# Tokenizer of a vision tower: constants in fewer, longer transfers, diagonals by one product, one tap on ScalarE, pointwise products half by half

**Trace summary.** The page is one execution under the profiler, slowest core; times in us unless marked ns, Lnnn a source line. Parts: engine busy times, 40 slices in busy tenths (PEclk is TensorE's granted clock), DMA queues, the critical chain, the costliest instruction groups (busy, mean ns, idle before and its releaser), DMA issues.

```text
span 238.4 us, 4702 instructions; the slowest of 8 cores (235.2 to 238.4 us)
## 1 busy us (share of the span) xinstructions
PE 220.6 (93%) x1895; PEld 170.5 (72%) x1895; DVE 118.8 (50%) x339; ACT 97.7 (41%) x192; POOL 56.1 (24%) x76
## 2 busy tenths in 40 slices
PE   7689899889999999999999989889999989899794
PEld 3478568366868699999675748785867668579693
DVE  1683874933396441221527349786062352554633
ACT  2613234446247550011344357776163405562113
POOL 5796790620000220029473400000000001000000
PEclk9999999999979999999999999999999999999998
DMA  5999999996300095299799167000000000000000
GB/s 100 246 244 217 343 307 337 337 328 233 102 0 3 19 355 158 65 264 292 217 235 288 37 160 290 0 0 3 0 0 1 4 0 3 0 0 3 0 3 13
DMA packets 9622, 31.03 MB, mean 130 GB/s; under 512 B 1744, under 2 KB 3100, under 8 KB 9248
## 3 DMA queue, kind: packets, MB, share of 16 engines
q1 hardware_dynamic: 9456, 30.14, 43.4%
q10 hardware_dynamic: 144, 0.59, 0.8%
HBM read 30.64 MB, written 0.08 MB: 129 GB/s over the span
## 4 chain that ended last, share of the span: by engine, by line
PE 72%; DVE 15%; DMA 4%; ACT 3%; issue 2%; SPq 1%; DVEq 0%; ACTq 0%
PE ps L1162 10%; PE ps L1209 7%; PE ps L186 7%; PE ps L1196 5%; PE ps L1428 5%; DMA early<-in_pl_w 4%; PE ps L1448 4%; PE ps L824 3%; PE ps L585 3%; PE ps L1417 2%; DVE early L405 2%; PE ps L1418 2%; PE ps L816 2%; PE ps L864 2%; PE ps L1385 2%
## 5 line engine op out<-in xcount | busy, mean ns | idle before, releaser
L186 PE MATMUL ps<-idle 128*128 128x512 bf16 x169 | 44.2, 391 | 1.3 <-POOL idle L1741 1.3
L186 PEld LDWEIGHTS ps<-idle 128*128 128x128 bf16 x169 | 16.7, 101 | 16.6 <-issue 2.5
L181 ACT ACT_TABLE_LOAD x21 | 26.9, 1283 | 1.1 <-PEq L1969 0.7
L1162 PE MATMUL ps<-xm,big_w 128*128 128x102 f32 (+1 forms) x192 | 23.4, 271 | 0.0
L1229 ACT ACTIVATE early<-ps 128x408 f32<-128x408 f32 (+2 forms) x18 | 7.6, 422 | 38.1 <-PE ps L1196 30.4
L1162 PEld LDWEIGHTS ps<-xm,big_w 128*128 128x128 f32 (+1 forms) x192 | 21.6, 182 | 1.1 <-ACT xm L520 0.3
L1288 DVE TENSOR_TENSOR ht<-early,ps 128x408 f32<-128x408 f32 (+2 forms) x18 | 8.5, 471 | 27.2 <-ACT early L1229 19.5
L1209 PE MATMUL ps<-big_w,ht 128*128 128x192 f32 (+1 forms) x96 | 18.4, 331 | 1.3 <-DVE ht L1288 1.3
L1209 PEld LDWEIGHTS ps<-big_w,ht 128*128 128x128 f32 (+1 forms) x96 | 15.3, 190 | 1.6 <-DVE ht L1288 1.6
L1767 POOL MEMSET early<- 128x384 f32 x1 | 0.4, 418 | 63.5 <-DVE xn L510 63.5
L387 POOL TENSOR_SCALAR early<-ident,vec 96x96 f32<-96x96 f32 x27 | 14.2, 543 | 3.7 <-DMA ident<-in_ident 3.7
(11 more groups left out here) (257 smaller groups left out, 420.5 us busy)
## 6 DMA issues: line engine op xcount, KB each, us to landing
big_w<-in_m_up SPq DMA_DIRECT2D x8, 768.0 KB, 18.9
big_w<-in_soft_w SPq DMA_DIRECT2D x8, 576.0 KB
big_w<-in_m_down SPq DMA_DIRECT2D x8, 384.0 KB, 20.8
big_w<-in_m_up SPq DMA_DIRECT2D x8, 288.0 KB, 6.7
attn_w<-in_a_qk SPq DMA_DIRECT2D x1, 1152.0 KB, 7.0
big_w<-in_m_down SPq DMA_DIRECT2D x8, 144.0 KB, 8.4
attn_w<-in_m_shared_up SPq DMA_DIRECT2D x1, 1152.0 KB, 9.0
attn_w<-in_a_qk SPq DMA_DIRECT2D x1, 960.0 KB, 16.2
```

The lines of the kernel that those rows point to most:

```text
L181: act.activation(warm[:, c:c + 1], eps[:, :], fn)
L186: pe.matmul(ps[:, bank, :], idle[:, 0:128], idle, start=True, stop=True)
L1162: m = pe.matmul(ps[0:rows_, 2 * (e % 2) + w, NT * m4:NT * m4 + NT], up[:, w, rows_ * m4:rows_ * m4 + rows_], tok(xm[:, 0, :])[:, :, 0:T], ...
```

**Timings so far.**

- time, median of 3: 239.06 us (237.93 to 239.15)
- the profiled execution: its own time: 240.32 us
- its span on the slowest core (cores 235.2 to 238.4): 238.4 us
- busy in the span: PE 220.6, DVE 118.8, ACT 97.7, POOL 56.1 us
- chain that ended last, by engine: PE 72%, DVE 15%, DMA 4%, ACT 3%

**Reference program.**

```python
def dwconv(x, wd, wp, bp):
    y = conv(x, wd, pad=((1, 1), (1, 1)), groups=x.shape[1])   # 3x3 depthwise
    return conv(y, wp, bp)                                     # 1x1 pointwise

loc = conv(x, pl_w, pl_b, stride=16)
loc = dwconv(gelu(loc), pl_dw, pl_pw, pl_pwb)
g = wavelet_packet(x)
g = gelu(conv(g, pg_w1, pg_b1))
g = gelu(dwconv(g, pg_dw, pg_pw, pg_pwb))
glob = conv(g, pg_w2, pg_b2)
gate = 0.5 * (jnp.tanh(alpha) + 1.0)
h = (1.0 - gate) * loc + gate * glob
h = relu(dwconv(h, f1_dw, f1_pw, f1_pwb))
h = relu(dwconv(h, f2_dw, f2_pw, f2_pwb))
h = dwconv(loc + h, f3_dw, f3_pw, f3_pwb)
t = layernorm(h as tokens) * ln_g + ln_b
# the RWKV block that follows
xk = x * time_mix_k + xx * (1.0 - time_mix_k)     # xx: x of the token before; xv, xr alike
k = jnp.einsum('btc,oc->bto', xk, Wk)             # v, r alike
```

**Patch.** Eight of the constants are laid out differently: the Haar matrix becomes extra columns of the patches, and identity, vectors, live mask, input bias, router weights and causal mask become one tensor `consts`, loaded behind `pg_w1`. `w_kvro` moves ahead of `rows`. Each set of nine diagonals is one product of two broadcast views, f2's now on GpSimd. The first odd tap (tap 1) of each convolution is computed by ScalarE. The pointwise products run input half 1 first, and wait for VectorE's half 0 only then. The patch products are split around depthwise pg. The tokenizer's fillers go from (3, 3, 3, 2, 3, 1) to ones. GpSimd's RWKV weights take six tensor products in place of twelve scalar ones.

```diff
-    "start": 8, "haar": 6, "tokenizer": (3, 3, 3, 2, 3, 1),
+    "start": 8, "haar": 6, "tokenizer": (1, 1, 1, 1, 1, 1),
...
+        def tap(name, half, n):
+            return taps_of(name, half)[:, n:n + 1]
+        def make_diagonals(eng, name):
+            return eng.tensor_tensor(diagonal[CONVS.index(name)], ident[0:DH, 0:DH].unsqueeze(1).to_broadcast([DH, 9, DH]),
+                                     taps_of(name, 1).unsqueeze(2).to_broadcast([DH, 9, DH]), ALU.mult)
+        OUT_HALVES = [(0, 1), (1, 0), (1, 0), (0, 1), (1, 0)]
...
+            def patch_products(part):
+                pe.wait_ge(S[f"pl_loaded{part}"], 16)
+                for oh in range(2):
+                    for k in range(3 * part, 3 * part + 3):
+                        m = pe.matmul(ps[0:DH, oh, 0:NC], pl_w[:, k, oh * DH:oh * DH + DH], patches[:, k, :],
+                                      start=k == 0, stop=k == 5)
+                    if part == 1:
+                        m.then_inc(S["conv_mm"], 1)
...
-            for part in range(2):
-                pe.wait_ge(S[f"pl_loaded{part}"], 16)
...
+            patch_products(0)
...
-                for oh in range(2):
-                    for k in range(2):
+                for k in (1, 0):
+                    if conv is not None:
+                        pe.wait_ge(S[("dw_done", "dw_ev")[k]], conv + 1)
+                    for oh in OUT_HALVES[i]:
                         m = pe.matmul(ps[0:DH, bank + oh, 0:NC], pw[:, i, k, oh * DH:oh * DH + DH], src[:, k, :],
-                                      start=k == 0, stop=k == 1)
-                    m.then_inc(S["pw_mm"], 1)
+                                      start=k == 1, stop=k == 0)
+                        if k == 0:
+                            m.then_inc(S["pw_mm"], 1)
...
             depthwise("pg")
+            patch_products(1)
             pe.wait_ge(S["pw_loaded0"], 16)
-            convolved(0)
-            pointwise(0)
+            pointwise(0, 0)
+            stay_warm(pe, WARM["tokenizer"][0], 4)
             pe.wait_ge(S["conv_ev"], 4)
             depthwise("pl")
-            convolved(1)
-            pointwise(1)
+            stay_warm(pe, WARM["tokenizer"][1], 4)
+            pointwise(1, 1)
...
-            pe.wait_ge(S["img_mixed"], 2)
+            pe.wait_ge(S["img_mixed"], 1)
             depthwise("f1")
...
+            def begin_odd_taps(i):
+                if i > 0:
+                    act.wait_ge(S["dw_done"], i)
+                name = CONVS[i]
+                act.activation(spread(odd_taps), window(CONV[name][0], 0, 0, 1), ACT.Copy, scale=tap(name, 0, 1))\
+                    .then_inc(S["odd_begun"], 1)
...
             convolved(2, dwo[0][:, 1, :])
-            act.wait_ge(S["consts_loaded"], 16 * NCONST)
+            act.wait_ge(S["consts_loaded"], 16 * 4)
             act.activation(ln_scale[:, :], row("ln_g"), ACT.Copy, scale=live[:, 0:1])
...
+            act.wait_ge(S["pw_ev"], 7)
+            begin_odd_taps(3)
             convolved(3, dwo[1][:, 1, :])
+            act.wait_ge(S["img_mixed"], 4)
+            begin_odd_taps(4)
             act.wait_ge(S["zeroed"], 3)
+            load_table(act, ACT.Sqrt)
             act.wait_ge(S["dw_mm"], 5)
...
-                for tap in range(9):
-                    dy, dx = divmod(tap, 3)
...
-                    if tap < 2:
+                for t in (0, 2, 3, 4, 5, 6, 7, 8):
+                    x = window(img, 0, *divmod(t, 3))
+                    to = acc[t % 2]
+                    if t == 0:
+                        ins = v.tensor_scalar(to, x, tap(name, 0, t), None, ALU.mult)
                     else:
-                        ins = v.scalar_tensor_tensor(to, x, w, to, ALU.mult, ALU.add)
-                    link(ins, behind=0 if tap == 8 else 1)
+                        if t == 3:
+                            v.wait_ge(S["odd_begun"], CONVS.index(name) + 1)
+                        ins = v.scalar_tensor_tensor(to, x, tap(name, 0, t), to, ALU.mult, ALU.add)
+                    link(ins, behind=0 if t in (0, 8) else 1)
...
+            make_diagonals(v, "pg").then_inc(S["dve_diagonal"], 1)
+            v.wait_ge(S["conv_ev"], 1)
+            conv("pg")
...
-                for half in range(2):
-                    pool.tensor_scalar(w_mix[:, 0, i, half, :], w_kvro[:, i, half, :], col(m, half), None, ALU.mult)
...
+                pool.tensor_tensor(w_mix[:, 0, i, :, :], w_kvro[:, i, :, :], now, ALU.mult)
+                pool.tensor_tensor(w_mix[:, 1, i, :, :], w_kvro[:, i, :, :], past, ALU.mult)\
+                    .then_inc(S["weights_mixed"], 1)
...
-            sp.dma_start(patches, a["patches"]).then_inc(S["patches_loaded"], 16)
-            sp.dma_start(haar, a["haar"]).then_inc(S["haar_loaded"], 16)
-            sp.dma_start(vec[:, :, :], a["vec"]).then_inc(S["vec_loaded"], 16)
-            sp.dma_start(consts[0][0], consts[0][1]).then_inc(S["vec_loaded"], 16)
+            sp.dma_start(patches_and_haar, a["patches"]).then_inc(S["patches_loaded"], 16)
             for m2 in range(2):
                 sp.dma_start(pg_w1[:, m2, :, :], a["pg_w1"][:, m2, :, :]).then_inc(S[f"pg_loaded{m2}"], 16)
+            sp.dma_start(consts[:, :], a["consts"]).then_inc(S["vec_loaded"], 16)
...
+            sp.dma_start(w_kvro, a["w_kvro"]).then_inc(S["kvro_loaded"], 16)
             sp.wait_ge(S["zeroed"], 4)
-            for dst, src, signal in consts[1:]:
-                sp.dma_start(dst, src).then_inc(S[signal], 16)
-            sp.dma_start(w_kvro, a["w_kvro"]).then_inc(S["kvro_loaded"], 16)
+            sp.dma_start(rows[:, :], a["rows"].partition_broadcast(128)).then_inc(S["consts_loaded"], 16)
+            for at in (0, 64):
+                sp.dma_start(clsrow[at:at + 2, :], a["cls"]).then_inc(S["consts_loaded"], 16)
+            sp.dma_start(xt_store[DH:DH + 1, :, 1:1 + NX], a["mark"]).then_inc(S["consts_loaded"], 16)
```

More of the change, by code:

```diff
@@ L52 @@
 NROW = _at
+CONSTS = {}
+_at = 0
+for _n, _w in [("ident", 128), ("vec", 2 * NVEC), ("live", 2), ("inb", 6), ("wrouter", 34), ("cmask", T)]:
+    CONSTS[_n] = (_at, _w)
+    _at += _w
+NCONST = _at
 EARLY = 11136
@@ L120, in vit_tower @@
         ht = sb("ht", 128, 8, NX)
-        ident = sb("ident", 128, 128)
+        consts = sb("consts", 128, NCONST)
         rows = sb("rows", 128, NROW)
-        vec = sb("vec", DH, 2, NVEC)
         clsrow = sb("clsrow", 128, D)
-        live = sb("live", 128, 2)
         ln_scale = sb("ln_scale", 128, D)
         ln_shift = sb("ln_shift", 128, D)
-        inb = sb("inb", 128, 6)
         soft_high = sb("soft_high", 128, SOFT_HIGH)
         soft_high_at = nc.sbuf_base - 4 * SOFT_HIGH
-        wrouter = sb("wrouter", 128, 2, 17)
-        cmask = sb("cmask", 128, T)
         stats = sb("stats", 128, 6)
@@ L141, in vit_tower @@
         idle = sb("idle", 128, 256)[:, :].bitcast(BF16)
+        ident, live, inb, cmask = (cut(consts, CONSTS[n][0], CONSTS[n][1]) for n in ("ident", "live", "inb", "cmask"))
+        vec = cut(consts, CONSTS["vec"][0], 2, NVEC, rows=DH)
+        wrouter = cut(consts, CONSTS["wrouter"][0], 2, 17)
         xt = xt_store[0:DH, :, 1:1 + NX]
@@ L166, in vit_tower @@
         S = {n: sem(n) for n in (
-            "vec_loaded patches_loaded haar_loaded pl_loaded0 pl_loaded1 pg_loaded0 pg_loaded1 pw_loaded0 pw_loaded1 "
+            "vec_loaded patches_loaded pl_loaded0 pl_loaded1 pg_loaded0 pg_loaded1 pw_loaded0 pw_loaded1 "
             "consts_loaded kvro_loaded ffn_loaded zeroed rows_cleared folded "
-            "dve_chain act_chain gate_ready warm_ready lines_ready dve_diagonal pool_diagonal act_diagonal weights_mixed "
+            "dve_chain act_chain gate_ready warm_ready lines_ready dve_diagonal pool_diagonal odd_begun weights_mixed "
             "conv_mm conv_ev haar_mm haar_ev dw_mm dw_ev dw_done pw_mm pw_ev img_mixed f3_mm "
@@ L191, in vit_tower @@
         pg_w1 = cut(early, 1152, 2, 3, D)
-        haar = cut(early, 2304, 128)
-        pw = cut(early, 2816, 6, 2, D, rows=DH)
+        pw = cut(early, 3020, 6, 2, D, rows=DH)
         RB = SIDE * NB
         NC = NP * NB
-        patches = cut(early, 5120, 6, NC)
+        patches_and_haar = cut(early, 2304, 6 * NC + 128)
+        patches, haar = cut(early, 2304, 6, NC), cut(early, 2304 + 6 * NC, 128)
         bands = cut(early, 5708, 2, 3, NC)
@@ L210, in vit_tower @@
                      diagonal[0]]
-        MADE_BY = {"pg": ("dve", 1), "pl": ("pool", 1), "f1": ("pool", 2), "f2": ("act", 1), "f3": ("pool", 3)}
+        MADE_BY = {"pg": ("dve", 1), "pl": ("pool", 1), "f1": ("pool", 2), "f2": ("pool", 3), "f3": ("pool", 4)}
         odd_taps = cut(early, 10772, NC, rows=DH)
@@ L228, in vit_tower, with taps_of @@
                 "f3": (img_a, None)}
+        def taps_of(name, half):
+            return vec[:, half, TAPS[name]:TAPS[name] + 9]
+        def tap(name, half, n):
[4 more added lines that the diff above has]
+        OUT_HALVES = [(0, 1), (1, 0), (1, 0), (0, 1), (1, 0)]
```

(145 more changed lines are left out.)

6 lines of the change are left out of this document (removed).

**Estimate beforehand.** The tokenizer's chain was taken to set the end until about 33 us. Gains of -1.9 at the mixing and -0.45, -0.3, -0.55 at f1, f2, f3 made -3.2; costs of 0.4 and 0.2 left -2.6: 236.4 us, range 234.3 to 238.6.

**Outcome.** The changed kernel takes 248.96 us (246.42 to 249.35), beside 239.11 us (237.93 to 239.33) for the kernel before: a ratio of 1.04, 95% interval 1.0323 to 1.0478. The profiled execution took 249.17 us, its span is 247.3 us on the slowest core.

What follows compares the result with a forecast made beforehand.

Steps and rivals of the forecast that it cites:

- The tokenizer sets the end, and what it gains or loses lasts: Until about 33 us the tokenizer's chain of loads, TensorE products and VectorE taps sets the end; savings there should last.
- The patch weights land 1.0 us earlier, the first half about 11.1 us: Tokenizer loads: one 168 KB transfer replaces short-row transfers, so patch weights land 1.0 us earlier, halves about 11.1 and 13.0.
- TensorE runs without a gap from the first patch half to depthwise pl: Tokenizer: patch halves, depthwise pg and pointwise follow without waits, so depthwise pl comes at 16.2 us instead of 17.97.
- The half-by-half order and fewer fillers leave that gain whole: Tokenizer: the earlier depthwise pl is kept in full, about -1.9 us at the mixing.
- GpSimd's diagonals and mixed weights have slack: GpSimd's diagonals and scaled RWKV weights are not on the path; no cost was priced for them.
- the sum: Whole kernel: -1.9 us at the mixing, f1, f2, f3 -0.45, -0.3, -0.55, together -3.2; less 0.4 and 0.2, net -2.6.
- Each later convolution loses a tap, and f2 stalls: Each loses a 0.23 us VectorE tap and half of 0.59; f2 stalls on ScalarE: f1, f2, f3 -0.45, -0.3, -0.55.
- The load of `rows`, now behind the RWKV weights, costs 0.4 us near 22.7, the pointwise weights 0.2: The 872 KB rows follow w_kvro, arriving near 22.7 us where ScalarE asks at about 22.2: +0.4 us; pointwise weights +0.2.
- The strongest way to slower: Nine fewer fillers drop TensorE to half clock, doubling some 6 us of products: 242.5 us; chance of slower 0.09.

**Why the prediction was wrong.**

**Main cause.** The change made the kernel 9.9 us slower because GpSimd's new two-tensor products hold up VectorE's work one for one, on the tokenizer's path, and TensorE, left waiting with fewer fillers, drops to its lower clock. In the changed kernel a tap of pl took 0.88 us beside RWKV-weight products of 0.84 us, and a tap of pg up to 1.69 beside diagonals of 1.64; taps that nothing held up took 0.31. It is the form of GpSimd's operation and not its length: beside scalar operations of 0.76 to 1.02 us on the same weights pl's taps took 0.31, one of them 0.46. The kernel with GpSimd's operations back in scalar form and with more fillers took 238.04 us; the changed kernel with its waits filled, so that all clocks stayed at 0.983 or more and only the taps were long, 244.06; the change as it is, 248.96. Counted from 239.1 us before, that is -1.1 for the rest of the change, +6.0 for the held-up taps and +4.9 for the clock; the first two of these kernels differ also in their fillers and in who makes f2's diagonals, so the parting is a rough one. The RWKV weights weigh most: with them alone back in scalar form the kernel took 242.28 us, and their products put alone into the kernel before made it 1.9% slower, by some 4.5 us (ratio 1.0189, interval 1.013 to 1.0248). The diagonals' products were not undone alone, so their share stays open.

The Trainium skill, "SBUF — State Buffer", section "Who interferes with whom", says that a VectorE instruction with two SBUF inputs contends with a GpSimd instruction that reads SBUF, and that the pair of ports which the two engines share is an exclusive lock. For GpSimd's two-tensor products the trace agrees: 0.88 us for a tap beside 0.84 us products. For its scalar operations it does not agree in full, though these read SBUF too: in the kernel before, beside operations of 0.52 to 0.63 us, the taps took 0.31 to 0.42, and the measurement decides.

Point by point:

- *The tokenizer sets the end, and what it gains or loses lasts.* Right, with the other sign: on the slowest core its last product started 8.5 us later (40.98 beside 32.44 us), the span grew by 8.9.
- *The patch weights land 1.0 us earlier, the first half about 11.1 us.* Right in direction and undersized: on the slowest cores TensorE began on that half at 10.28 us, 1.9 earlier than before.
- *TensorE runs without a gap from the first patch half to depthwise pl.* Failed: pg's pointwise product waited 2.5 us for the taps, and depthwise pl started at 18.12 us, not 16.2.
- *The half-by-half order and fewer fillers leave that gain whole.* Failed for the fillers: with all GpSimd operations in scalar form and the few fillers, single cores fell to a mean clock as low as 0.958 and the kernel took 241.52 us; more fillers brought 238.04. The order was not tried alone.
- *GpSimd's diagonals and mixed weights have slack* (the sum puts their new form at nothing). This step failed first, and carries the outcome. GpSimd was ready in time, as it says (the last RWKV weights at 23.2 us). What was not asked is what its operations do to VectorE while they run: the sum counted nine operations made into one as free, and the one is what blocks. The held-up taps alone cost some 6.0 us.
- *Each later convolution loses a tap, and f2 stalls.* Right in kind, but a smaller gain: f1's taps and sum took 2.34 us in place of 2.44, 0.10 less and not the 0.23 forecast for a tap, and f2's taps halted for 0.26 us after the second; the profile names a VectorE tap as the releaser, so that ScalarE caused it is not shown. At half clock TensorE's depthwise product of f2 (3.26 us) outlasted the taps and hid it.
- *The load of `rows`, now behind the RWKV weights, costs 0.4 us near 22.7, the pointwise weights 0.2.* About right where it can be seen: in the changed kernel with scalar GpSimd operations, ScalarE's scale on the fastest core waited 0.59 us, until 21.90, for the last of the loads that go with `rows`; in the one that has more fillers as well, TensorE on the slowest core waited 0.44 us for the pointwise weights. In the changed kernel itself all is late by then and nothing waits.
- *The sum of -3.2 us, -2.6 net.* Not reached even with short taps and the clock up: with scalar GpSimd operations and more fillers the change is worth 1.1 us. Two reasons can be seen, and their shares are open. The sum was read on the slowest core, which waited for each load; another core of the same execution waited for none of the patch weights and started the tokenizer's last product 2.45 us earlier (29.99 beside 32.44). With the change the latest core's span fell by 1.9 us, the earliest's by 0.6. And the clock is paid for in that kernel: 3.5 us of fillers lie on its chain of waits between 14.8 and 25.7 us, where the sum had fewer fillers than before.
- *The strongest way to slower: half clock for some 6 us of products, 242.5 us.* The clock did fall and cost 4.9 us, near the 6 that were priced, but at a chance of 0.09 and put down to the fillers alone, where the waits for the long taps had a part in it: with short taps, few fillers in place of more cost 3.5 us (241.52 beside 238.04). The long taps themselves came on top.

**What to carry to other kernels.**

Before operations move to GpSimd or are merged there, look at what VectorE does in the same stretch: one tap in a chain pays the whole length of one GpSimd two-tensor product, so merging nine short scalar operations into one long product makes the chain's step longer even where GpSimd's own work shrinks. A wait that lets TensorE's clock fall costs twice, so see which waits a removed filler or a late engine leaves open. A gain read on a core that came late is in part its lag: here the latest core's span fell by 1.9 us, the earliest's by 0.6, so read the sum on an early core too.

**What the runs showed of the hardware.**

- GpSimd's two-tensor product holds up VectorE's one-tensor operations too: beside it a `tensor_scalar` of 96x98, from SBUF to SBUF, took 0.91 us in place of 0.26.
- The hold-up goes both ways: in the changed kernel GpSimd's first product of 96x864, which started beside VectorE's own of 1.05 us, took 2.50 us, the later three 1.64; with GpSimd in scalar form two of its eighteen operations of 96x96 for pl and f1 took 1.38 and 1.42 us, each beside such a VectorE product, where the median was 0.57.
- On GpSimd one product of 96x864, not held up, took 1.64 us, nine scalar operations of 96x96 about 9 x 0.57 = 5.1; six products of 96x384 about 5 us, twelve scalar operations of 96x192 about 9.7. GpSimd gained by a factor of two to three, and VectorE paid for it.
- TensorE's clock fell also under the old fillers, with the RWKV weights' products put alone into the kernel before, when it waited 3.1 us for VectorE with nothing to do: 0.50 of full speed from 30 to 36 us, and 1.00 again from 39 us on.
